# Slot product of a soft mixture of experts: one fp32 product in place of three rounded ones

## What was changed

`disp_slots` on TensorE takes `y` and `d` as full fp32 operands in one matmul call instead of the three calls of `mm3`. The steps that rounded and split them go away: on ScalarE `disp_y`, on VectorE `disp_split_y` and `disp_d`. ScalarE's copy of `d` out of PSUM stays, now without rounding, and its semaphore (`d_copied`) is what `disp_slots` and `disp_dT` wait for. `y` now has four buffers, one for each image of a group, in two tensors (`y01` and `y23`), so VectorE's `disp_y` has no wait on an earlier image. A wait of ScalarE before the first weight rounding of the experts (`y_split`) goes too. The product with the class token (`ycls3`, `d3`) is unchanged.

```diff
-        y, yT_hi, yT_lo, lsb, dT, y_hi, y_lo, d_hi, d3 = phase(
-            ("y", [P, 2, R, D], f32), ("yT_hi", [P, C, NQ], f32r), ("yT_lo", [P, C, NQ], f32r),
+        y01, yT_hi, yT_lo, lsb, dT, y23, _, d, d3 = phase(
+            ("y01", [P, 2, R, D], f32), ("yT_hi", [P, C, NQ], f32r), ("yT_lo", [P, C, NQ], f32r),
             ("lsb", [P, 2, R, M], f32), ("dT", [P, E, NQ], f32),
-            ("y_hi", [P, 2, R, D], f32r), ("y_lo", [P, 2, R, D], f32r),
-            ("d_hi", [P, 2, R, M // 2], f32r), ("d3", [3, M // 2], f32r))
+            ("y23", [P, 2, R, D], f32), ("spare", [P, 2, R, D], f32),
+            ("d", [P, 2, R, M // 2], f32), ("d3", [3, M // 2], f32r))
+        y = (y01, y23)
...
# TensorE
             def disp_dT(g, i):
                 if i >= 1:
-                    pe.wait_ge(d_split, g * IT + i)
+                    pe.wait_ge(d_copied, g * IT + i)
...
             def disp_slots(g, i):
                 b, k = i // 2, i % 2
-                pe.wait_ge(y_split, g * G + b + 1)
-                pe.wait_ge(d_split, g * IT + i + 1)
+                pe.wait_ge(y_ready, g * G + b + 1)
+                pe.wait_ge(d_copied, g * IT + i + 1)
...
                     for r in range(R):
-                        mm3(bank(6 + c), y_hi[:, b % 2, r, c * P:(c + 1) * P],
-                            y_lo[:, b % 2, r, c * P:(c + 1) * P], d_hi[:, k, r, :], d_lo[:, k, r, :],
-                            r == 0, False)
+                        nc.tensor.matmul(bank(6 + c), y[b // 2][:, b % 2, r, c * P:(c + 1) * P], d[:, k, r, :],
+                                         start=r == 0, stop=False)
...
# ScalarE
-            def disp_y(g, b):
-                n, k = g * G + b, b % 2
-                act.wait_ge(y_ready, n + 1)
-                if b >= 2:
-                    act.wait_ge(slots_ready, (g * IT + 2 * b - 2) * C)
-                copy(y_hi[:, k, :, :], y[:, k, :, :]).then_inc(y_rounded, 1)
...
-                copy(d_hi[:, i % 2, :, :], bank(4, 2).rearrange("p (r n) -> p r n", r=R)).then_inc(d_rounded, 1)
+                copy(d[:, i % 2, :, :], bank(4, 2).rearrange("p (r n) -> p r n", r=R)).then_inc(d_copied, 1)
...
-                        act.wait_ge(y_split, (g + 1) * G)
...
# VectorE
             def disp_y(g, b):
-                n, k = g * G + b, b % 2
-                if b >= 2:
-                    dve.wait_ge(yT_ready, n - 1)
-                    dve.wait_ge(y_split, n - 1)
-                else:
+                if b < 2:
                     dve.wait_ge(xT_ready, (g + 1) * G)
...
-            def disp_split_y(g, b):
-                n, k = g * G + b, b % 2
-                dve.wait_ge(y_rounded, n + 1)
-                lo(y_lo[:, k, :, :], y[:, k, :, :], y_hi[:, k, :, :]).then_inc(y_split, 1)
...
-            def disp_d(g, i):
-                dve.wait_ge(d_rounded, g * IT + i + 1)
-                lo(d_lo[:, i % 2, :, :], bank(4, 2).rearrange("p (r n) -> p r n", r=R), d_hi[:, i % 2, :, :])\
-                    .then_inc(d_split, 1)
```

More of the change, by code:

```diff
@@ L103, in vit_tower @@
         cexp = keep("cexp", [P, G, R, M])
-        d_lo, = phase(("d_lo", [P, 2, R, M // 2], f32r))
         edge = keep("edge", [P, G, R, D])
@@ L252, in vit_tower @@
         y_ready = sem("y_ready")
-        y_rounded = sem("y_rounded")
-        y_split = sem("y_split")
         yT_ready = sem("yT_ready")
@@ L266, in vit_tower @@
         d_ready = sem("d_ready")
-        d_rounded = sem("d_rounded")
-        d_split = sem("d_split")
+        d_copied = sem("d_copied")
         dc3_ready = sem("dc3_ready")
@@ L651, in disp_yT @@
                         m = transpose(bank(0)[:, c * NQ + r * P:c * NQ + (r + 1) * P],
-                                      y[:, b % 2, r, c * P:(c + 1) * P])
+                                      y[b // 2][:, b % 2, r, c * P:(c + 1) * P])
                 m.then_inc(yT_ready, 1)
@@ L1136, in group @@
                 disp_exp(g, 0)
-                disp_y(g, 0)
                 disp_lsb(g, 2)
@@ L1167, in group @@
                         disp_lsb(g, i + 3)
-                    if i % 2 == 0 and i // 2 + 1 < G:
-                        disp_y(g, i // 2 + 1)
                     if i == 2 or i == 4:
@@ L1518, in disp_y @@
                     q = b * R + r
-                    m = nc.vector.tensor_scalar(y[:, k, r, :], hres[:, b, r, :], mv2[:, q, 0:1], s2[:, q:q + 1],
+                    m = nc.vector.tensor_scalar(y[b // 2][:, b % 2, r, :], hres[:, b, r, :], mv2[:, q, 0:1], s2[:, q:q + 1],
                                                 ALU.subtract, ALU.mult)
                 m.then_inc(y_ready, 1)
-            def disp_split_y(g, b):
-                n, k = g * G + b, b % 2
-                dve.wait_ge(y_rounded, n + 1)
-                lo(y_lo[:, k, :, :], y[:, k, :, :], y_hi[:, k, :, :]).then_inc(y_split, 1)
             def disp_yT(g, b):
@@ L1694, in group @@
                 disp_scale(g, 0, link)
-                disp_split_y(g, 0)
                 disp_maxT(g, 1, link)
-                disp_d(g, 0)
                 disp_max(g, 0, link)
@@ L1702, in group @@
                         disp_y(g, 3)
-                    if i % 2 and i // 2 + 1 < G:
-                        disp_split_y(g, i // 2 + 1)
                     if i % 2 and i + 3 < IT:
@@ L1708, in group @@
                         disp_slots(g, i)
-                        disp_d(g, i + 1)
+                    if i + 2 < IT:
                         disp_maxT(g, i + 2, link)
-                    elif i + 2 < IT:
-                        disp_maxT(g, i + 2, link)
-                        disp_d(g, i + 1)
                     if i == IT - 1:
@@ L1722, in group @@
                         disp_y(g, 2)
-                    if i == IT - 2:
-                        disp_d(g, i + 1)
                     if i + 2 < IT:
```

## The program it belongs to

```python
xn = rmsnorm(x, norm_gamma)
sn = rmsnorm(slot_embeds, slot_norm_gamma)
logits = jnp.einsum('bnd,esd->bnes', xn, sn)
dispatch = jax.nn.softmax(logits, axis=1)
slots = jnp.einsum('bnd,bnes->besd', xn, dispatch)
```

## Baseline

| | before |
|---|---|
| three runs, median (lowest to highest), us | 1483.21 (1475.69 to 1485.5) |
| profiled execution: span, us | 1478.4 |
| mean granted TensorE clock, share of full speed | 0.971 |
| busy: TensorE matmul (PE) | 1366.3 us, 92% |
| busy: TensorE weight load (PEld) | 1173.8 us, 79% |
| busy: VectorE (DVE) | 1009.5 us, 68% |
| busy: ScalarE (ACT) | 845.7 us, 57% |
| share of the chain that ended last | PE 81%, DVE 9%, ACT 5%, issue 4% |

### Its profile

How to read it: one execution, slowest core, us unless ns; L and a number is a source line. 1 busy time by engine, 2 the same in 40 slices (tenths; PEclk the granted TensorE clock), 3 DMA queues, 4 the chain that set the end, 5 groups by cost and what they waited for, 6 DMA issues and landing times.

```text
span 1478.4 us, 26255 instructions
## 1 busy us (share of the span) xinstructions
PE 1366.3 (92%) x8399; PEld 1173.8 (79%) x8399; DVE 1009.5 (68%) x2081; ACT 845.7 (57%) x1692; POOL 352.7 (24%) x283
## 2 busy tenths in 40 slices
PE   5877999999988999999998798999999899999998
PEld 4776768888887667888897666888889766888888
DVE  6777867777847775778775787777785787444434
ACT  3146766556525776555643686655653587656552
POOL 0000024444201003444300002444410101444430
PEclk9889989999999898999999999999999999999999
DMA  4000014343100003343400001434310001333310
GB/s 147 22 1 1 1 44 142 121 129 115 48 31 1 1 12 114 112 133 105 123 8 24 1 1 53 145 108 131 114 47 30 1 1 37 100 96 99 92 47 29
DMA packets 90261, 94.90 MB, mean 64 GB/s; under 512 B 6788, under 2 KB 81976, under 8 KB 90168
## 3 DMA queue, kind: packets, MB, share of 16 engines
q1 hardware_dynamic: 90168, 93.77, 20.4%
HBM read 85.90 MB, written 4.21 MB: 61 GB/s over the span
## 4 chain that ended last, share of the span: by engine, by line
PE 81%; DVE 9%; ACT 5%; issue 4%; SPq 1%; DMA 1%; DVEq 0%; ACTq 0%
PE ps L482 25%; PE ps L484 23%; PE ps L483 23%; PE ps L487 7%; PE ps L501 2%; PE ps L712 1%; ACT dT L1039 1%; DVE tmx L1548 1%; DVE d_lo L1227 1%; DVE xT_lo L1227 1%; ACT d_hi L869 1%; DVE tneg L1552 0%; DVE yT_lo L1227 0%; DVE tdl L1553 0%; DMA sgam<-ffn_slot_norm_gamma_dram 0%
## 5 line engine op out<-in xcount | busy, mean ns | idle before, releaser
L482 PE MATMUL ps<-w_hi,hT_lo 128*128 128x256 f32 x1024 | 291.5, 285 | 0.6
L484 PE MATMUL ps<-w_hi,hT_hi 128*128 128x256 f32 x1024 | 289.5, 283 | 0.0
L483 PE MATMUL ps<-w_lo,hT_hi 128*128 128x256 f32 x1024 | 289.2, 282 | 0.0
L446 POOL TENSOR_TENSOR w_lo<-w_in,w_hi 128x512 fp32r<-128x512 f32 x128 | 165.2, 1292 | 483.3 <-ACT w_hi L869 483.3
L1069 ACT ACTIVATE ps<-ps,b1T 128x512 f32<-128x512 f32 x256 | 167.9, 656 | 130.8 <-PE ps L484 130.8
L1227 DVE TENSOR_TENSOR hT_lo<-ps,hT_hi 128x512 fp32r<-128x512 f32 x256 | 173.7, 686 | 82.3 <-ACT hT_hi L869 71.6
L451 POOL TENSOR_TENSOR w_lo<-w_in,w_hi 128x512 fp32r<-128x512 f32 x128 | 165.8, 1295 | 250.4 <-DVE w_hi L1603 250.4
L482 PEld LDWEIGHTS ps<-w_hi,hT_lo 128*128 128x128 f32 x1024 | 194.5, 190 | 22.8 <-DVE eo_f L1610 10.8
L482 PE MATMUL ps<-slot_hi,w_lo 128*128 (+1 forms) x512 | 206.3, 403 | 4.6 <-ACT d L869 3.3
L483 PE MATMUL ps<-slot_lo,w_hi 128*128 (+1 forms) x512 | 203.8, 398 | 0.0
L484 PE MATMUL ps<-slot_hi,w_hi 128*128 (+1 forms) x512 | 203.2, 397 | 0.0
(11 more groups left out here) (289 smaller groups left out, 2920.4 us busy)
## 6 DMA issues: line engine op xcount, KB each, us to landing
w_in<-in_L_ffn_w_dram SPq DMA_DIRECT2D x256, 256.0 KB, 2.9
xrow<-in_x_dram SPq DMA_DIRECT2D x14, 768.0 KB, 5.0
b_b<-in_L_ffn_b_dram SPq DMA_DIRECT2D x32, 128.0 KB, 3.1
out_dram<-hres SPq DMA_DIRECT2D x16, 256.0 KB, 2.3
gray<-gray SPq DMA_DIRECT2D x28, 112.0 KB, 2.2
x_p<-in_x_dram SPq DMA_DIRECT2D x2, 768.0 KB, 4.8
sn_n<-n_L_ffn_slot_embeds_dram SPq DMA_DIRECT2D x1, 1024.0 KB, 9.8
gray<-gray SPq DMA_DIRECT2D x28, 15.0 KB, 2.1
```

The costliest lines, as they stand in the source:

```text
L446: nc.gpsimd.tensor_tensor(w1_lo[:, q, :, :], w1_in[:, q % 2, :, :], w1_hi[:, q, :, :].bitcast(f32), ALU.subtract).then_inc(w1_split, 1)
L482: nc.tensor.matmul(o, w_lo, x_hi, start=first, stop=False, skip_group_check=shared)
L483: nc.tensor.matmul(o, w_hi, x_lo, start=False, stop=False, skip_group_check=shared)
L484: return nc.tensor.matmul(o, w_hi, x_hi, start=False, stop=last, skip_group_check=shared)
```

## Timing with the edit

| | before | changed |
|---|---|---|
| runs timed together (20 each): median (lowest to highest), us | 1481.64 (1472.45 to 1490.43) | 1474.65 (1466.71 to 1478.54) |
| profiled execution: own time, us | not noted | 1466.71 |
| profiled execution: span, us | 1478.4 | 1464.8 |
| mean granted TensorE clock | 0.971 | 0.985 |

A forecast was written before the change was run, and what follows sets the result against it. The prediction took TensorE to bound the kernel, busy 92% of the span. From 1483 us it added 21 for the fp32 products and took off 10 for shorter waits: 1494 us, range 1481 to 1505.

The forecast's parts named there:

- the term of what comes back: On TensorE's path in dispatch: most of its waits for d_lo go and some clock returns, 10 us back in all.
- 6.4 us in all: TensorE's waits for d_lo in dispatch, one of 2.13 us at a group's first product; most of this goes.
- off the path: The removed roundings and subtractions on ScalarE and VectorE were claimed to lie mostly off the path, except TensorE's d_lo waits.
- 0.16 us a product, 21 us in all: Dispatch slot products on TensorE: fp32 0.86 us a call against 0.70 for three passes; 128 products cost about 21 us more.
- the edge filter's two records a call: Existing fp32 product: 72 calls show as 144 records; from its pitch, 0.43 us expected per 512-column record.
- 1.4 us a group at most: Dispatch products at half clock after the d_lo wait: a shorter wait may spare some 1.4 us a group at most.
- The strongest way to the other side: Lighter VectorE and ScalarE close small dispatch gaps, clock stays up, 21 us paid back: 1480 us; no separate chance given.

## Looking back

### Why the prediction was wrong

The prediction was 1494 us (1481 to 1505), a loss of about 10; measured were 1474.65 us, a gain of 7 (ratio 0.9951, 0.9933 to 0.9969).

**Main cause.** The kernel got faster because VectorE no longer subtracts to make d_lo (32 times 1.22 us), ahead of the slot products and ahead of VectorE's own further work. With three passes kept and only this subtraction and its wait left out (a second pass with d_hi stands in for the one with d_lo), the kernel took 1459.67 us, 21.6 less than before (16 to 27 by the interval). The fp32 product itself makes it slower: with it, and the subtraction and its wait put back, the kernel took 1496.56 us, 15.3 more than before (7 to 23). The two add up to the change: 15 - 22 = -7.

**The step that failed** is the term of what comes back, which the prediction added up from TensorE's waits for d_lo, "6.4 us in all", and some clock to "10 us back in all". It was 22, since the subtraction also delayed VectorE's own later work, which the prediction had put off the path. Distances between marks on TensorE's timeline show where, in us per group; each is the shortest of the first three groups, which leaves out what half clock adds:

| stretch | before | three passes, no subtraction | fp32, subtraction kept | changed |
|---|---|---|---|---|
| first logits to item 0 | 17.69 | | | 16.43 |
| item 0 to item 6 | 56.16 | 53.90 | 59.28 | 57.07 |
| item 6 to the first hidden product | 9.98 | 9.02 | 9.96 | 9.02 |
| first slot product of item 7 to the end | 3.97 | 3.98 | 4.63 | 4.63 |

An empty cell had half clock in every group; two products of the experts between the last two rows, 2.9 us at full clock before and after, are left out. The subtraction costs 1.26 + 2.26 + 0.96 = 4.48 us a group, 17.9 in all. Of this the waits at items 0 and 6 are 1.26 and about 1.34. The list of TensorE's waits named d_lo for only three waits (6.4 us) and gave the same wait at item 6, 2.04 us in each group, and the one at item 0 of the last group to "issue"; the prediction took the name and left out the 10.2 us under it. The rest, 0.92 within the other items and 0.96 ahead of the group's last transposes, is VectorE's own queue. From item 0 to item 5 TensorE took 47.7 us before, 47.8 with the subtraction made but not waited for ahead of the slot products, and 46.8 without it. Ahead of the last transposes the subtraction also pushes two small instructions of VectorE into GpSimd's work, where they take 1.23 and 1.19 us in place of 0.16 each; how much of the 0.96 is this and how much the subtraction's own 1.22 us stays open.

**Wait or queue.** When TensorE's slot products no longer waited but VectorE still made the subtraction, the kernel took 1479.76 us against 1483.09 (ratio 0.997, 0.994 to 1.000). At item 0 the wait came back (from the first logits to item 0 in the first group, at full clock, 16.44 us in place of 17.69). At item 6 nothing did: TensorE started 1.2 us earlier and reached the last back transposes 8.19 us later in place of 6.9, since the last maximum and exponential of the group still had to come through VectorE's queue. It stood idle there for 4.12 us, and half clock behind that cost a part of the gain (the eight transposes took 1.97 us, at full clock 1.25). So shortening TensorE's own wait gives little; the rest of the time was had only by taking the work away.

**The product.** 0.16 us a product, 21 us in all, was foreseen; 15.3 was measured, and the traces give 15.1 (below), so this term was too large by some 6 us. Where TensorE runs without a gap an item costs 0.64 to 0.67 us more, four times the foreseen 0.16. At two items of a group (1 and 6), which other engines held up anyway, the longer product filled a wait. The size was read rightly from the edge filter's two records a call: four records of 512 columns take 1.88 us and one alone 0.59, so they follow each other by (1.88 - 0.59) / 3 = 0.43 us. The Trainium skill, page "FP8 and Floating Point Precision", section "TensorE Precision Notes", says that true FP32 is four passes through the array; the trace is near that, with 0.86 us for a call of two records against 4 x 0.23 = 0.92 us for four rounded passes.

**The clock.** The prediction gave it 1.4 us a group at most. In the trace of before, spells at 1.2 GHz stand in dispatch behind TensorE's idle 2 us at items 0 and 6, but not behind each of them; in the trace of the changed kernel, its fastest execution, with 0.87 and 0.78 us idle there, none does. The clock that is missing in the trace of before would give it a far larger share than it has, because half clock costs nothing where TensorE would have waited anyway: from the start of item 6 to the last back transposes the first group took 6.91 us at 0.54 of the clock, the second 6.95 at 0.94. With the idle time at three places of a group filled by useless matmuls, no wait of the chain shortened, the time fell from 1483.09 to 1476.47 us (ratio 0.9950, 0.9920 to 0.9981): 7 us, 3 to 12, is what the clock was worth there; with only two of the three filled, the idle time moved to the third and no gain could be measured (0.9991, 0.9968 to 1.0013). At full clock the stretches above explain 2.6 us of the gain of 7 (4 x (-1.26 + 0.91 - 0.96 + 0.66)); that the other 4 to 5 us are the clock fits this bound, but was not measured alone. The clock did rise with the change: it was 0.961 to 0.975 in 44 executions of the kernel before, 0.975 to 0.985 in the 20 of the changed one, and within either kernel 0.01 of it goes with some 10 us (straight-line fits: 9.5 and 10.6). Taken over to the two kernels, that would make the rise worth the whole gain, so how much of the 7 us came by way of the clock stays open. The Trainium skill, page "TensorE: Matmul & The Clock Gate", section "HAM oscillation", says that waits between bursts of matmuls, there for DMA, throw the array back to half rate; the filled waits agree, since with all three filled every group ran at full clock from item 0 on.

**The strongest way to the other side** was named rightly in kind: a lighter VectorE closes gaps and the clock stays up, 1480 us. It came nearest to what happened and was still too slow by 5 us.

**The buffers for y** and the roundings of y made no difference that shows: the run without the subtraction kept the old two buffers and both roundings of y and had the full gain, and with the subtraction kept the new buffers came with a loss of 15.3 us, and the product alone explains 15.1 of it, 4 x (59.28 - 56.16 + 4.63 - 3.97).

### What to carry to other kernels

A step on an engine that seems to have time can still bound the kernel, if what the busy engine needs next stands behind it in the same queue: follow the queue's order across the item, not only the wait that the profile names. A wait given to "issue" is to be checked by hand against the end of the instructions that the program makes it wait for. And the granted clock of a stretch does not price the clock, since half clock counts only where the busy engine would not have waited; the lengths of like stretches at either clock do, and so does a run in which the idle time is filled with useless work.

### What the runs showed of the hardware

VectorE's two instructions of 128x4 elements with both inputs in SBUF took 1.23 and 1.19 us in place of 0.16 while GpSimd's subtractions of 1.29 us each ran, at the end of all four groups of the kernel before. With the weight rounding moved later, a scaling of 128x256 and a cast of 128x4 were held up in their place (1.64 us for two, 1.23 us for one), and the kernel took 1484.59 us against 1481.78, not faster (ratio 1.0025, 0.9996 to 1.0054). The Trainium skill, page "SBUF — State Buffer", section "Who interferes with whom", says that VectorE shares a pair of ports with GpSimd and that one of the two blocks for the other's whole instruction; the trace agrees, the two being longer by 1.07 and 1.03 us, a little less than one GpSimd instruction.
